# Quads evicted four neighbours at a time, with clears split up, weights loaded sooner, zero matmuls before one gram and a new order of the tail

**Profile.** The page is one execution under the profiler, slowest core; times in us unless marked ns, Lnnn a source line. Parts: engine busy times, 40 slices in busy tenths (PEclk is TensorE's granted clock), DMA queues, the critical chain, the costliest instruction groups (busy, mean ns, idle before and its releaser), DMA issues.

```text
span 124.1 us, 2519 instructions
## 1 busy us (share of the span) xinstructions
PE 101.9 (82%) x1003; PEld 84.2 (68%) x1003; DVE 72.7 (59%) x144; ACT 71.8 (58%) x161; POOL 69.0 (56%) x71
## 2 busy tenths in 40 slices
PE   6919429999999999999792299957999969937992
PEld 2308127777787787888691199947998878926990
DVE  4068899777975977995008831892583423850112
ACT  4096920479788997756508911990599513982111
POOL 3887897788887788888787878787810000000000
PEclk9999985999999999999999657999999999999999
DMA  2699977627357111114992212121200000000000
GB/s 60 174 259 239 246 168 207 194 73 209 103 155 207 45 59 40 33 42 119 349 284 62 63 42 67 44 63 48 62 22 0 0 5 5 0 0 0 5 0 1
DMA packets 5561, 11.65 MB, mean 94 GB/s; under 512 B 1994, under 2 KB 3006, under 8 KB 5422
## 3 DMA queue, kind: packets, MB, share of 16 engines
q1 hardware_dynamic: 3482, 7.28, 20.8%
q0 software_dynamic: 2048, 4.20, 12.3%
q10 hardware_dynamic: 20, 0.02, 0.1%
HBM read 11.49 MB, written 0.00 MB: 93 GB/s over the span
## 4 chain that ended last, share of the span: by engine, by line
PE 70%; DVE 18%; ACT 8%; issue 3%; DVEq 0%
PE work_ps L359 16%; PE work_ps L361 15%; PE work_ps L379 14%; DVE pairs L510 9%; PE h_ps L416 5%; PE work_ps L347 4%; ACT pairs L510 4%; PE h_ps L430 4%; PE work_ps L390 3%; PE h_ps L390 3%; PE h_ps L435 2%; DVE embT L545 2%; DVE embT L497 2%; DVE pick L527 2%; DVE pairs L546 1%
## 5 line engine op out<-in xcount | busy, mean ns | idle before, releaser
L314 POOL DMA_INDIRECT emb<-in_tbl,idx x64 | 68.1, 1065 | 20.8 <-issue 18.9
L359 PE MATMUL work_ps<-pick,hi 125*128 125x512 f32 x80 | 33.3, 417 | 5.7 <-DVE lo L532 5.7
L510 DVE COPY pairs<-work_ps 27x128 f32<-27x128 f32 (+7 forms) x80 | 22.3, 279 | 22.7 <-PE work_ps L379 20.4
L527 DVE TENSOR_SCALAR pick<-idb,rowid 125x1024 fp32r<-125x1024 f32 x40 | 28.8, 759 | 10.5 <-PE work_ps L361 6.0
L497 ACT COPY embT<-work_ps 128x512 f32<-128x512 f32 x23 | 23.7, 1114 | 15.2 <-PE work_ps L361 15.2
L361 PE MATMUL work_ps<-pick,lo 125*128 125x512 f32 x80 | 32.1, 402 | 0.0
L510 ACT COPY pairs<-work_ps 27x128 f32<-27x128 f32 (+7 forms) x80 | 20.5, 256 | 19.0 <-PE work_ps L379 17.1
L359 PEld LDWEIGHTS work_ps<-pick,hi 125*128 125x128 f32 x80 | 15.7, 196 | 10.9 <-DVE lo L532 6.3
L379 PE MATMUL work_ps<-embT 128*59 128x54 f32 x512 | 16.9, 233 | 6.8 <-DVE embT L497 3.4
L379 PEld LDWEIGHTS work_ps<-embT 128*59 128x59 f32 x512 | 16.3, 149 | 7.8 <-DVE embT L497 3.8
L361 PEld LDWEIGHTS work_ps<-pick,lo 125*128 125x128 f32 x80 | 15.6, 195 | 3.0
(11 more groups left out here) (41 smaller groups left out, 56.1 us busy)
## 6 DMA issues: line engine op xcount, KB each, us to landing
raw<-in_tbl SPq DMA_DIRECT2D x9, 448.0 KB
emb<-in_tbl,idx POOLq DMA_INDIRECT x64, 2.9
w1p<-in_w_pairs SPq DMA_DIRECT2D x1, 1024.0 KB
w2s<-in_w SPq DMA_DIRECT2D x1, 512.0 KB
raw<-in_tbl SPq DMA_DIRECT2D x9, 52.0 KB
raw<-in_tbl SPq DMA_DIRECT2D x2, 224.0 KB
bot<-in_bottom SPq DMA_DIRECT2D x1, 256.0 KB, 9.3
w1b<-in_w_bottom SPq DMA_DIRECT2D x1, 256.0 KB
```

The source lines that it names most:

```text
L314: pool.indirect_dma_start(emb[:, t % 2, slot - FIRST_GATHERED, :], None, tables[f], bass.IndirectOffsetOnAxis(ap=idx[:, t, f:f + 1], axis= ...
L359: nc.tensor.matmul(acc, hi[:, k % SPLITS, chunk, :], pick[:, c, half, :], start=(c + half == 0), stop=False)
L510: copy(dst.rearrange("p g (k m) -> p g k m", k=BANKS), src.rearrange("p k m g -> p g k m")).then_inc(done, 1)
L527: nc.vector.tensor_scalar(pick[:, c], idb[:, k % IDBS], rowid[:, c:c + 1], None, ALU.is_equal).then_inc(s_pick, 1)
```

**Starting point.**

| | before |
|---|---|
| median of 3 runs | 125.65 us (125.22 to 126.19) |
| the profiled execution | 125.89 us |
| its span | 124.1 us |
| TensorE matmul busy | 101.9 us (82%) |
| VectorE busy | 72.7 us (59%) |
| ScalarE busy | 71.8 us (58%) |
| GpSimd busy | 69.0 us (56%) |
| mean granted TensorE clock | 0.959 |

**Reference program.**

```python
e = jnp.stack([tbl_f[ids[:, f]] for f in range(26)], axis=1)   # (512, 26, 128), written out per table
all_emb = jnp.concatenate([r_bottom_output[:, None, :], e], axis=1)      # (512, 27, 128)
gram = jnp.einsum('bfd,bgd->bfg', all_emb, all_emb)
z = gram[:, triu_i, triu_j]                                    # 351 products a sample
h = jnp.concatenate([z, r_bottom_output], axis=1)              # (512, 479)
h = jnp.maximum(h @ W_top1 + b_top1, 0.0)                      # 512 wide
h = jnp.maximum(h @ W_top2 + b_top2, 0.0)                      # 256 wide
return h @ W_top3                                              # (512, 1)
```

**Change tried.** It has five parts. (1) The eviction of a turned quad goes over samples outside and the four places inside, so the four neighbouring places of a sample are written one after the other; before it went place by place, one element every 32. (2) The two clears that VectorE did after the first one-hot (the places 27 to 31 of `embT`, and `pairs`) are cut into four each and done between the tables. (3) SyncE issues the first layer's weights right after the last table, without a wait for the last one-hot. (4) Of the 13 zero matmuls at the start, 9 go behind the first two spreads of ids, and 20 new ones (`f0`, each 128x512 bf16) stand between the quad `q22` and the gram `g1`. (5) The order changes: `q23` ahead of `a00`, `q32` ahead of `b1`, `c1`, `a20` and `a21` ahead of `g3`, and the last tile's first two layers (`z1`, `z2`) around `b2`, ahead of `c2`.

```diff
-WARM = 13
+WARM = (4, 9)
+FILL = 20
 ORDER = """
     o0 o1 q00 o2 q01 o3 q02 o4 r0 q03 o5 q10 o6 q11 o7 q12 o8 q13 o9
-    q20 g0 q21 q22 g1 a00 a01 a02 a03 q23 g2 b0 a10 a11 a12 a13 c0 q30 q31 b1
-    q32 q33 g3 a20 a21 a22 a23 c1 b2 c2
+    q20 g0 q21 q22 f0 g1 q23 a00 a01 a02 a03 g2 b0 a10 a11 a12 a13 c0 q30 q31 q32 b1 c1
+    a20 q33 a21 g3 a22 a23 z1 b2 z2 c2
 """
-    return steps + [("last_layer1", LAST, 0), ("last_layer2", LAST, 0), ("last_layer3", LAST, 0)]
+    return steps + [("last_layer3", LAST, 0)]        # z1 and z2 are last_layer1 and last_layer2
...
-            sp.wait_ge(s_turn, turn("onehot", 0, ONEHOT - 1))
             sp.dma_start(w1p[:], w1_pairs).then_inc(s_w1, 16)
...
+            def fill(bank, times):
+                for _ in range(times):
+                    nc.tensor.matmul(bank.rearrange("p n b -> p (n b)"), zeros[:, 0:P], zeros[:], start=True, stop=True)
+
             pe.wait_ge(s_zeros, 1)
-            for _ in range(WARM):
-                nc.tensor.matmul(h1_ps[:, :, :].rearrange("p n b -> p (n b)"), zeros[:, 0:P], zeros[:], start=True, stop=True)
+            fill(work_ps[:, 0], WARM[0])
...
             for k in range(AHEAD):
                 spread_ids(k)
+            fill(work_ps[:, 0], WARM[1])
...
+                if step == "fill":
+                    fill(h2_ps[:, :, :], FILL)
...
-                src = work_ps[:, BANK[n], 0:len(slots), :]
-                dst = embT[:, t * P:(t + 1) * P, slots[0]:slots[-1] + 1].rearrange("p b s -> p s b")
+                src = work_ps[:, BANK[n], 0:len(slots), :].rearrange("p s b -> p b s")
+                dst = embT[:, t * P:(t + 1) * P, slots[0]:slots[-1] + 1]
...
-            nc.vector.memset(embT[:, :, NF:SLOT], 0.0).then_inc(s_pad, 1)
-            nc.vector.memset(pairs[:], 0.0).then_inc(s_clear, 1)
             for step, t, i in STEPS:
                 if step == "onehot" and i + 1 < ONEHOT:
                     one_hot(i + 1, 0, 1)
                     low_parts(i + 1)
                     one_hot(i + 1, 1, CHUNKS // 2)
+                    if 2 <= i < 2 + TILES:
+                        nc.vector.memset(embT[:, (i - 2) * P:(i - 1) * P, NF:SLOT], 0.0).then_inc(s_pad, 1)
+                    if 4 <= i < 4 + PAIR_CHUNKS:
+                        nc.vector.memset(pairs[:, i - 4, :], 0.0).then_inc(s_clear, 1)
```

More of the change, by code:

```diff
@@ L119, in plan @@
     steps = []
-    names = {"o": "onehot", "r": "bottom", "q": "quad", "g": "gram", "a": "layer1", "b": "layer2", "c": "layer3"}
+    names = {"o": "onehot", "r": "bottom", "q": "quad", "g": "gram", "a": "layer1", "b": "layer2", "c": "layer3", "f": "fill"}
+    ends = {"z1": "last_layer1", "z2": "last_layer2"}
     for word in ORDER.split():
+        if word in ends:
+            steps.append((ends[word], LAST, 0))
+            continue
         step = names[word[0]]
         steps.append((step, 0, int(word[1:])) if step == "onehot" else (step, int(word[1]), int(word[2:] or 0)))
-    return steps + [("last_layer1", LAST, 0), ("last_layer2", LAST, 0), ("last_layer3", LAST, 0)]
+    return steps + [("last_layer3", LAST, 0)]
 STEPS = plan()
@@ L369, in gram @@
                 if t == 0:
-                    pe.wait_ge(s_pad, 1)
+                    pe.wait_ge(s_pad, TILES)
                 else:
@@ L558, in _ @@
                     if t == 0:
-                        dve.wait_ge(s_clear, 1)
+                        dve.wait_ge(s_clear, PAIR_CHUNKS)
                     dve.wait_ge(s_gram, t + 1)
@@ L617, in _ @@
                     if t == 0:
-                        act.wait_ge(s_clear, 1)
+                        act.wait_ge(s_clear, PAIR_CHUNKS)
                     act.wait_ge(s_gram, t + 1)
```

**Forecast.** TensorE sets the pace until the tenth one-hot, then gathers and moves of pairs. Gains of 0.4 us (second gram), 0.4 (q23's eviction) and 0.2 (tail) sum to 1.0 off 125.65: 124.6 us, range 122.4 to 126.6.

**After the run.** Change in run time: +1.3%.

| | before | after |
|---|---|---|
| median, four runs each | 125.49 us (125.22 to 126.19) | 127.27 us (126.68 to 127.60) |
| ratio, with its 95% interval | | 1.0128 (1.0071 to 1.0185) |
| the profiled execution | 125.89 us | 127.60 us |
| its span | 124.1 us | 125.8 us |
| TensorE busy | 101.9 us | 109.7 us |

The change is slower by 1.3%. Put beside the kernel before once more, on the chip of the last experiments, it gave 1.0087 (1.002 to 1.0154). Executions of one kernel spread by up to 5 us, so a ratio with an interval compares those within 1.5% of the fastest of their kernel, a median is that of all executions, and where there is no interval all four times are given.

A forecast was written before the change was run, and what follows sets the result against it.

The forecast's parts named there:

- the front: Start to first gram: without the two clears and the low clock after them, the one-hots end some 5 us sooner.
- the wait for q22 and the zeros: Before the second gram: q22 waits for gathers until 67.5 us, zeros take 5, gram starts at 73.1, ends 0.4 us sooner.
- the eviction: Evictions of turned quads: 1.05 to some 0.65 us each, only q23's on the path, 0.4 us gained.
- The step that failed: the tail: Around the fourth gram: about 2.3 us less after its pairs, about 2.1 us more ahead of it, net 0.2 us gained.
- The second failed term: the clock elsewhere: Second gram: runs in 3.7 us instead of 5.66; no fall of the clock is counted for later grams.
- The way to slower that was named: Zeros before second gram: low clock throughout, 8.5 us, gram ends some 3 us later, about 127.7 us; slower by over 1% 0.15.

**Why the prediction was wrong.**

**The cause.** The change was forecast at 124.6 us, in a range of 122.4 to 126.6, and took 127.27: 1.3% slower than before (1.0071 to 1.0185), where 0.8% faster was forecast. Its split clears, divided first zeros, early weights, new evictions and place of q23 are together a real gain: with the 20 zeros ahead of the second gram left out and the old order of the tail put back, the kernel took 121.9 us (119.2 to 124.4) beside 126.8 for the kernel before. What each of these parts is worth alone was not tried. Two placements of work in TensorE's order took that back. One is that of c1, a20 and a21 ahead of the fourth gram (the third layer of tile 1 and two of the four parts of tile 2's first layer): with the old order put back there, and the last tile's layers left ahead of c2, the kernel took 121.6 us (119.3 to 124.2), 5.6 us less than the change's 127.2. The other is that of the zeros behind q22, the third quad of tile 2: with only them left out it took 124.7 us (122.0 to 126.0), 2.5 us less by the medians; the fastest of these, which was the one profiled, had a span 5.7 us under that of the change (120.1 against 125.8). Which of the two cost more stays open. With the whole old tail put back and the zeros kept it took 126.5 us, 0.8 us less, since this also gives up what the new order wins behind the gram.

**Right: the front.** The forecast was that the one-hots would end some 5 us sooner, since the two clears and the low clock after them disappear. The first gram started at 56.09 us instead of 61.44.

**Right in kind, off in size: the wait for q22 and the zeros.** The forecast was that q22's gathers swallow that gain and that the zeros, in order behind q22, push the second gram to 73.1 us, to end 0.4 us sooner than before. It started at 71.99 and ended 1.5 us sooner. Two errors met: q22 was turned at 64.46 instead of the estimated 67.5, as its last gather was issued 2.5 us earlier than before (61.86 against 64.32) and had landed 2.5 us behind its issue instead of some 4.1; and the zeros took 6.29 us, not 5, since they began at a granted clock of 0.50. Before, the first layer's weights were moving until just then (349 and 284 GB/s in the slices from 59 to 65 us), and in the change they came at 34 to 41 us. Whether the gather landed faster for that is open: with the zeros ahead of q22, the last gather of q21 took 4.30 us to land while only 44 to 71 GB/s were moving. What the forecast left out is how dear the place was: without zeros the second gram started at 66.02 and took 5.51 us, and the third came 4.15 us sooner. The zeros stood behind the gap that they could have filled, the 4.1 us in which TensorE waited for q22; from 66.1 us on, when the pairs of the first gram were moved, the second gram had nothing else to wait for. Put ahead of q22 they took 5.11 us, in part in that gap, the second gram ended 3.4 us sooner than in the change (72.3 against 75.7), and the kernel took 122.5 us (ratio to the kernel before 0.9655, 0.9539 to 0.9771).

**Right: the eviction.** It was forecast to fall from 1.05 to 0.65 us, and fell to 0.71, with one such piece on the path. The Trainium skill, page "SBUF — State Buffer", section "Door 1: The DMA port swizzle", says that consecutive accesses within one 16-byte line run at full bandwidth and each new line costs. This trace agrees: four float32 places, 16 bytes, written one after the other took 0.71 us for 512 elements a partition, one place every 128 bytes 1.05 us. The order of the reads from PSUM changed with it, so the two are not separated here.

**The step that failed: the tail.** It was forecast as a gain of 0.2 us, from 2.3 us saved behind the pairs of the fourth gram and 2.1 us added ahead of it. From the third gram's end to the fourth's start the change took 15.0 us, before 12.0: 3.0 added, not 2.1. In it lie c1, a20 and a21 (0.53, 1.22 and 1.21 us of TensorE, by their starts), 0.71 us in which c1 waits for ScalarE's activation of the layer just done, and 0.45 us in which q32 waits for a bank of PSUM; against that stands the 1.15 us that the fourth gram waited before for the eviction of q33, and now doesn't. Behind it only 1.05 us was saved instead of 2.3. The forecast did say that these layers had filled the wait for the pairs, and charged their time ahead of the gram; what it put at nothing is the clock in the wait that they leave. VectorE moves the fourth gram's pairs for 6.19 us, and TensorE, with two parts of a layer left to do, waited 3.87 us. Then the clock fell: the 32 matmuls of the last tile's first layer took 5.37 us instead of 3.74, and those 1.6 us are more than what is missing of the 2.3. The same stretch before, where the 32 matmuls come last and at full clock:

```profile
100.20 2.70 PE L379 MATMUL work_ps<-embT 128*59 128x54 f32 x92 [1.15 <-DVE embT L497]
...
111.49 2.02 PE L416 MATMUL h_ps<-h,w2s 128*128 128x128 f32 x16 [1.96 <-ACT y L633]
...
115.75 3.74 PE L390 MATMUL work_ps<-pairs,w1p 128*128 128x128 f32 x32
```

With the old order ahead of the gram and the new one only behind its pairs, the wait was 1.10 us, those matmuls took 3.74, and the stretch from the end of the third gram to the end of the span was 33.0 us instead of 37.9. So the half of the new tail behind the pairs was sized well, and works once the other is gone: from the start of the fourth gram to the end of the span that kernel took 21.3 us, the kernel before 23.9.

**The second failed term: the clock elsewhere.** The forecast gave back 2.0 us of low clock in the second gram and took the clock to be full from there on. The second gram did run in 3.68 us instead of 5.66. But the third took 5.24 instead of 3.68, and the last tile's first layer 1.6 us more than before, as told above: 3.2 us, more than was won. Added up by the two profiles, the change is 1.5 us ahead at the end of the second gram and 0.3 us more at the start of the third, then loses 1.6 us in the third and 3.0 us up to the fourth, and wins 1.05 us behind it: 1.7 us slower in the span, where 1.0 us faster was forecast. The clock around the third gram isn't a matter of the wait just before it: that was 2.0 us in the change and 2.2 before, and with the zeros left out or ahead of q22 the wait was 1.97 us and the gram took 3.68. With neither the zeros nor the new tail it took 5.24. What decides there stays open; the range should have had room for it, as two such falls are worth 3 us here. The Trainium skill, page "TensorE: Matmul & The Clock Gate", section "HAM oscillation — how this bites in real kernels", describes a kernel whose clock falls in each wait for a transfer, so that the next stretch of matmuls starts at half rate. Behind the 4.11 us for q22's gathers this trace agrees: the granted clock was 0.50 from 64 to 68 us. Behind the 3.87 us for the pairs it agrees only in part: the matmuls began at a granted clock of 1.00 (112 to 114 us), and it was 0.56 from 114 to 116 us, when they were already running.

**The way to slower that was named** was a clock that stays low through all twenty zeros, for 8.5 us. It wasn't that: they took 6.29 us, and the second gram ended sooner than before, not later. That this way named about 127.7 us, close to the 127.27 measured, is chance.

**What to carry to other kernels.**

Work that is to keep TensorE's clock up belongs ahead of the instruction that waits, in its own order; behind it, the wait is not filled and the work is added to the path. Here 20 zeros behind the wait held the second gram back by 6.0 us and saved 1.8 in it; ahead of the wait they still ended that gram 0.7 us later than no zeros did, so even there their worth is not shown. Before an independent piece is moved forward out of a wait, ask what will fill the wait then: here c1, a20 and a21 were free behind the gram and cost 3.0 us ahead of it, plus 1.6 us of clock behind the wait that they left. When two parts of a new order pull apart, try them apart: the whole new tail cost 0.8 us beside the old one, its half behind the gram alone won 4.8 (126.5 to 121.6 us). That half together with the zeros ahead of q22, or with none, was not tried. When a change shifts a stage by some microseconds, count each later stretch of matmuls once at low clock for the range.

**What the runs showed of the hardware that was not expected.**

- The third gram took 3.68 us at full clock and 5.24 us with a fall in it, after nearly the same wait (1.97 to 2.23 us) each time. It was 3.68 in three profiles (the kernel before, no zeros, zeros ahead of q22) and 5.24 in five (the change twice, its zeros with either other tail, and neither zeros nor new tail). The layer just ahead of the last tile's shows the same: tile 2's second layer took 2.02 us in the kernel before, but 3.65 with the old tail and the zeros and 3.02 with neither, behind a wait of 1.94 to 1.96 us in all three.
- Where the last tile's first layer had waited 3.9 us for its pairs, its 40 matmuls took 6.2 us (the change twice, no zeros, zeros ahead of q22); in the kernel before, with the old tail and the zeros, and after a wait of 1.1 us, they took 4.6. With neither zeros nor new tail they took 6.0 us with no wait just ahead, since the clock had fallen earlier (0.50 from 108 to 111 us).
- GpSimd issued the gathers of one table and tile at an even 1.25 us (0.95 busy and 0.30 between) whenever VectorE was not at work on one-hots, while it moved pairs too. While it was at work on one-hots many came at 1.3 to 1.84 us; that VectorE is the cause was not tried. The last was issued at 86.8 us in the change and at 89.3 before.
